# Third layer's attention of a four-layer cross-attention model: the values become the stationary operand, in four column blocks of 32

## The chip, the cores and the metric

The kernel runs on all 8 cores of one Trainium2 chip. Each core holds 4 of the 32 batch items (OWN = 4) and runs the same program; nothing is exchanged between cores inside the part that changes. The metric is the device time in microseconds of the slowest core. Lower is better.

## The reference, cut to what matters

The model has four layers, each an attention and a feed-forward block. The change lies in the third layer's attention, `_L2_xattn_ref`, which attends within the 128 tokens of an item:

```python
q, k, v = (x @ W).reshape(B, T, H, hd).transpose(0, 2, 1, 3)   # H = 16 heads, hd = 8, T = 128
attn = where(mask, 0, q @ k.T * scale)
attn = conv 3x3 of each head's 128x128 map with that head's own kernel
attn = where(mask, -inf, attn)
p = softmax(attn, axis=-1)
out = einsum('bhqk,bhkd->bhqd', p, v)       # the weighted sum that the change rewrites
return out.transpose(0, 2, 1, 3).reshape(B, T, D) @ proj_W + proj_b
```

## The kernel before, in words

Each engine's stream is written out by hand; semaphores (`l2x` holds those of this attention) order the engines. The third layer's attention runs as four **slots**, one for each of a core's items (`for s in range(OWN)`), and each slot in six steps `t` (`NCH` = 6), one for each chunk of three map blocks. In a slot the engines form a pipeline:

- TensorE (PE) makes `scores` of two chunks at a time (at odd `t`), `convolve` of chunk t-1 (three matmuls of 384 columns), and `turn_maps` of chunk t-3 (three transposes of 128x128).
- VectorE (DVE) does `keep` (mask and move to SBUF), then `less_max` of chunk t-1 (add the mask, find the maximum, subtract).
- ScalarE (ACT) does `turned_out` of chunk t-3 (PSUM to the turned probabilities `PT2`) and `exponential` of chunk t-1.
- GpSimd (POOL) builds the kernel bands (`taps`) and masked queries (`qM`) of later slots.

The probabilities of item s-1 are complete, turned, only at step 2 of slot s. So the weighted sum of item s-1, `attend(i, u, k)`, stands in slot s. `ATTEND = {3: (0,), 4: (1, 2), 5: (3,)}` gives the steps at which its four quarters run. A quarter is four heads; a head is one float32 matmul with the turned probabilities of the head as stationary operand (`PT2[:, u, h, :]`, 128x128) and `vaug[:, u, h, :]` as moving operand, which has 9 columns: 8 of the head's values and a column of ones that gives the softmax's sum. PE runs a float32 matmul as two records, each with its own weight load, so the 16 heads of an item are 32 records. The result lies with the 128 queries on partitions in PSUM bank 7 (`av7`). At step 0 of slot s+1 DVE's `normed` takes the reciprocal of the sums and multiplies, which gives `o`; PE turns `o` (`outputs`), ACT copies it, PE projects it (`project2`), and DVE adds it to `x` (`updated`). The last item's sum has no slot left: its four quarters run behind the loop, between `context_values` (fourth layer) and the second hidden unit `up2(0, 1)` of the third layer's feed-forward block.

The first layer's attention already has the other form, in its own `attend(b, half)`, `weighted` (ACT) and `outputs_back` (PE): the values of a head are the stationary operand, in a block of 32 columns of which the even head of a pair fills 0 to 8 and the odd head 9 to 17, and the probabilities stream through:

```python
for j in range(2):
    for t in range(4):
        h = 2 * (4 * half + t) + j
        m = mm(ps[VROWS * t:VROWS * (t + 1), 6, half * P:(half + 1) * P], vblk0[0:NT, b % 2, h, :],
               PT0[0:NT, b % 2, h, :], j == 0, j == 1)
```

There the contraction is over 77 context tokens, and successive matmuls go to four groups of 32 output partitions.

Of the kernel before, what the change touches and what calls it, by code (L numbers as in the profile page):

```python
# [13 lines left out]
ALU = mybir.AluOpType  # L14
# [8 lines left out]
P = 128  # L23
# [7 lines left out]
NH = 16  # L31
# [118 lines left out]
def build(nc, A, out):  # L150
    with ExitStack() as ctx:
# [79 lines left out]
        hT = sb("hT", [P, 2, P])  # L231
        vaug = sb("vaug", [P, 2, NH, HD + 1])
        smx = sb("smx", [P, 2, NH])
# [76 lines left out]
        def context_stage(n):  # L310
# [23 lines left out]
        l2x = book.stage(STEPS, stats=2, mv=2, veps=1, rstd=1, hn=2, hT_ps=2, hT=2, q_ps=2, qT=2, kT=2, qM=2, v_ps=2, v=2,  # L334
                         taps=2 * 5, s_ps=2 * NCH, keep=2 * NCH, conv_ps=2 * NCH, biased=2 * NCH, smax=2 * NCH,
                         s_sub=2 * NCH, p=2 * NCH, pt_ps=2 * NCH, pt_act=2 * NCH, av_ps=2, rden=2, o=2, oT_ps=2, oT=2,
# [14 lines left out]
        def carve_l0x(*shapes):  # L351
# [27 lines left out]

        A0, PT2, qM, qT2, kT2, negm, h1_1 = carve(  # L380
            (2, NBLK, KP), (2, NH, P), (2, GBLK, HG, RB), (2, P), (2, P), (GBLK, P), (4, 2 * P), end=FOLD_AT)
        taps, tap3, keepm = carve((2, NG * 3, P), (3, NG * 3, P), (GBLK, P), at=FOLD_AT)
# [119 lines left out]

        def normed_dve(e, s, i, u, av, hd, dst):

            s.wait(e, "av_ps", i, u + 1)
            e.reciprocal(rden[:, u, :], av[:, :, hd]).then_inc(s["rden"], 1)
            s.wait(e, "rden", i, u + 1)
            e.tensor_tensor(dst, av[:, :, 0:hd], over(rden[:, u, :], 2, hd), ALU.mult).then_inc(s["o"], 1)

        LN = ("stats", "mv", "veps", "rstd")  # L510
# [8 lines left out]

        def av_slot(u):  # L520
            return ps[:, 6 + u, 0:NH * (HD + 1)].rearrange("p (h d) -> p h d", h=NH)

        av7 = av_slot(1)

# [49 lines left out]
        PT_LAG = 3  # L574
        ATTEND = {3: (0,), 4: (1, 2), 5: (3,)}

# [137 lines left out]
        def _(e):  # L714
# [21 lines left out]
            def keys_in(g, h):  # L736

                if g == 0:
                    e.wait_ge(s_const, 6)
# [91 lines left out]
        def _(e):  # L831
# [104 lines left out]
            queries(0)  # L936
            e.wait_ge(s_const, 6)
            half_keys_in(e, 0, 1)
# [230 lines left out]
            gate(0, 0)  # L1169
            context_values()  # L1170
            outputs(STEPS - 1, 1)
            pipelined2(step)
# [58 lines left out]
        def _(e):  # L1231
# [509 lines left out]
            e.wait_ge(s_w["l2"], 16 * len(LOADS["l2"]))  # L1741
            e.wait_ge(s_pad, 2)
            def tokens(i, u):
# [101 lines left out]
            for s in range(OWN):  # L1845
                last = s == OWN - 1
                for t in range(NCH):
# [198 lines left out]
        def _(e):  # L2046
# [71 lines left out]
            e.wait_ge(s_const, 5)  # L2118

# [59 lines left out]

            back = ps[:, 6, 2 * P:4 * P].rearrange("q (p c) -> q p c", c=VROWS)[:, :, 0:2 * (HD + 1)].rearrange("q p (j d) -> q p j d", j=2)  # L2180

            def over_sums(b):
                l0x.wait(e, "ob_ps", b, 1)
                e.reciprocal(rden0[:, :, :], back[:, :, :, HD]).then_inc(l0x["rden"], 1)

            def normed(b):
                l0x.wait(e, "rden", b, 1)
                l0x.wait(e, "oT_ps", b - 1, 1)
                e.tensor_tensor(o0.rearrange("q (p j d) -> q p j d", p=NPAIR, j=2), back[:, :, :, 0:HD], over(rden0[:, :, :], 3, HD), ALU.mult)\
                    .then_inc(l0x["o"], 1)  # L2190
# [325 lines left out]
            l1f.wait_end(e, "xup")  # L2516
            e.wait_ge(s_masks, 2)
            def values(i, u):
                l2x.wait(e, "v_ps", i, u + 1)
                e.tensor_copy(vaug[:, u, :, 0:HD], quarter(6, 3).rearrange("p (h d) -> p h d", h=NH)).then_inc(l2x["v"], 1)  # L2520

# [17 lines left out]
            def normed(i, u):  # L2539
                normed_dve(e, l2x, i, u, av7, HD, o[:, u, :].rearrange("p (h d) -> p h d", h=NH))  # L2540

# [188 lines left out]
        def _(e):  # L2730
# [61 lines left out]
            e.memset(zeros_of_keys(1), 0.0).then_inc(s_vinit, 1)  # L2792
            e.wait_ge(s_const, 5)
            front_rstd(0)
# [222 lines left out]
```

## Time and profile before

| | us |
|---|---|
| median of 3 runs | 635.64 |
| lowest and highest | 634.51 and 636.18 |
| the profiled execution's own time | 633.39 |
| its span (core 3, the slowest; the others 621.0 to 628.7) | 631.6 |
| PE busy | 546.3 (86%) |
| DVE busy | 397.0 (63%) |
| ACT busy | 280.8 (44%) |
| POOL busy | 201.2 (32%) |

The profile is of one execution on the slowest core. The span runs from the first to the last instruction; 1.8 us lie around it. Busy shares are averages over stages that are limited by different things, so a change in one stage is read from that stage's timeline: what each engine does, how long it stood idle, and what released it. The third layer's attention lies between about 375 and 484 us of the span.

### The profile page before, as it was taken

Reading aid. Unit: us, or ns where it says so; the run is one execution under the profiler, and the core shown is the slowest. Engines: PE = TensorE matmul, PEld = TensorE weight load, DVE = VectorE, ACT = ScalarE, POOL = GpSimd, SP = SyncE. Lnnn points to the kernel's source line nnn. Section 1 sums busy time; section 2 is a strip of 40 time slices with the busy share of each in tenths; the row PEclk is TensorE's granted clock in tenths of the full one; section 3 lists DMA queues with packets and bytes.
Section 4 is the critical chain, followed back from the end, with each engine's and each line's share of the span. In section 5 each row is a group of like instructions: output and inputs, shape, how many; then the busy total and the mean of one; then the engine's idle time right before and its main releaser. Section 6 shows DMA issues by size and latency. Waiting matters only on the chain.

```text
span 631.6 us, 12667 instructions; the slowest of 8 cores (621.0 to 631.6 us)
## 1 busy us (share of the span) xinstructions
PE 546.3 (86%) x4567; PEld 427.8 (68%) x4567; DVE 397.0 (63%) x1182; ACT 280.8 (44%) x666; POOL 201.2 (32%) x319
## 2 busy tenths in 40 slices
PE   2699989999994878989888659999899998789898
PEld 1477758777872767886556545666577876589897
DVE  5669959899864864349578715765755554773311
ACT  2257857787771443355522041322332213455443
POOL 5446545756321110001732172534010163230000
PEclk9769979999995795979998687999997998799999
DMA  7734443333201162362000080000000000000000
GB/s 145 208 101 117 119 99 96 82 97 94 71 2 38 45 206 68 101 218 69 1 1 2 12 254 2 0 1 2 0 2 4 9 0 1 1 2 1 1 9 9
DMA packets 40263, 36.10 MB, mean 57 GB/s; under 512 B 7773, under 2 KB 33829, under 8 KB 40074
## 3 DMA queue, kind: packets, MB, share of 16 engines
q1 hardware_dynamic: 39770, 34.94, 20.3%
q8 instruction: 37, 0.61, 0.4%
q10 hardware_dynamic: 432, 0.36, 0.2%
q14 instruction: 24, 0.20, 0.1%
HBM read 24.79 MB, written 0.26 MB: 40 GB/s over the span
## 4 chain that ended last, share of the span: by engine, by line
PE 67%; DVE 14%; ACT 6%; issue 5%; DMA 3%; SPq 3%; POOL 3%; DVEq 0%; POOLq 0%; ACTq 0%
PE ps L1233 62%; PE ps L1237 5%; DVE arena L2476 3%; ACT arena L833 2%; DMA arena<-bfly_dn_dram 1%; DMA arena<-bfly_up_dram 1%; SPq L717 1%; DVE x L2443 1%; ACT arena L862 1%; DVE arena L2390 1%; DMA arena<-arena 1%; DVE arena L2282 1%; DVE arena L440 1%; POOL arena L2864 1%; SPq L461 1%
## 5 line engine op out<-in xcount | busy, mean ns | idle before, releaser
L1233 PE MATMUL ps<-arena 128*77 128x128 bf16 (+11 forms) x3500 | 389.7, 297 | 29.2 <-DVE arena L2479 8.5
L1233 PEld LDWEIGHTS ps<-arena 128*128 128x128 f32 (+7 forms) x3500 | 301.6, 152 | 93.5 <-issue 29.1
L911 ACT ACTIVATE arena<-ps 77x512 f32<-77x512 f32 x128 | 75.1, 591 | 36.2 <-PE ps L1233 34.8
L833 ACT ACTIVATE arena<-ps 128x128 f32<-128x128 f32 (+6 forms) x195 | 65.4, 364 | 50.0 <-PE ps L1233 26.1
L1237 PE MATMUL ps<-eye,arena 128*128 128x128 f32 (+3 forms) x294 | 55.8, 291 | 12.0 <-DVE arena L440 4.1
L2159 DVE TENSOR_REDUCE smx<-ps 128x6 f32<-128x462 f32 (+1 forms) x96 | 52.1, 572 | 8.6 <-PE ps L1233 7.9
L1237 PEld LDWEIGHTS ps<-eye,arena 128*128 128x128 f32 (+3 forms) x294 | 34.6, 145 | 33.5 <-issue 22.6
L1214 ACT ACTIVATE arena<-ps,b 128x256 f32<-128x256 f32 x64 | 26.8, 471 | 25.4 <-PE ps L1233 25.0
L2071 DVE SCALAR_TENSOR_TENSOR x<-ps,comb,x 128x128 f32<-128x128 f32 x32 | 9.6, 345 | 35.6 <-PE ps L1233 35.6
L2533 DVE TENSOR_TENSOR arena<-ps,arena 128x384 f32<-128x384 f32 x24 | 13.4, 557 | 28.2 <-PE ps L1233 28.1
L2476 DVE RECIPROCAL arena<-ps 128x512 f32<-128x512 f32 x8 | 26.8, 3345 | 5.4 <-PE ps L1233 5.4
L1233 PE MATMUL ps<-arena,w0x 128*128 128x256 f32 (+2 forms) x44 | 20.4, 556 | 9.9 <-DMA b<-b_dram 5.4
L446 POOL TENSOR_TENSOR veps<-mv,eps 128x2 f32<-128x2 f32 (+1 forms) x12 | 2.3, 194 | 81.9 <-DVE mv L434 81.8
L1233 PE MATMUL ps<-w0x,arena 128*77 128x128 f32 (+1 forms) x128 | 25.9, 320 | 2.8 <-DVE x L2195 0.6
L1125 ACT ACTIVATE arena<-arena 128x384 f32<-128x384 f32 x24 | 12.6, 525 | 33.6 <-DVE arena L2537 33.6
L1233 PE MATMUL ps<-hTall,arena 128*128 128x256 f32 x96 | 26.6, 412 | 0.9 <-ACT hTall L1056 0.9
L1115 ACT ACTIVATE arena<-ps 128x336 f32<-128x336 f32 (+1 forms) x40 | 12.3, 353 | 33.3 <-PE ps L1237 33.0
L1233 PEld LDWEIGHTS ps<-w0x,arena 128*77 128x77 f32 (+1 forms) x128 | 18.2, 182 | 10.8 <-ACT arena L833 7.8
L2864 POOL TENSOR_TENSOR arena<-band,kern 128x768 f32<-128x768 f32 x12 | 18.1, 1504 | 17.4 <-PE ps L1233 16.8
L1028 ACT ACTIVATE arena<-ps 128x258 f32<-128x258 f32 (+1 forms) x24 | 10.9, 456 | 26.0 <-PE ps L1233 25.6
L836 ACT ACTIVATE arena<-ps,b 128x256 f32<-128x256 f32 (+3 forms) x37 | 15.4, 461 | 13.1 <-PE ps L1233 13.1
L1155 ACT ACTIVATE arena<-ps 128x512 f32<-128x512 f32 (+1 forms) x16 | 8.7, 542 | 27.4 <-PE ps L1233 27.4
(279 smaller groups left out, 763.5 us busy)
## 6 DMA issues: line engine op xcount, KB each, us to landing
arena<-arena SPq DMA_DIRECT2D x96, 64.0 KB, 2.1
arena<-arena SPq DMA_DIRECT2D x54, 57.8 KB
arena<-w_dram SPq DMA_DIRECT2D x8, 256.0 KB, 3.4
arena<-w_dram SPq DMA_DIRECT2D x1, 2048.0 KB, 10.5
arena<-bfly_up_dram SPq DMA_DIRECT2D x7, 256.0 KB, 3.0
arena<-bfly_dn_dram SPq DMA_DIRECT2D x7, 256.0 KB, 2.9
x<-x_dram SPq DMA_DIRECT2D x3, 512.0 KB, 6.0
arena<-wkv_dram SPq DMA_DIRECT2D x1, 1024.0 KB, 8.5
```

The costliest lines, as they stand in the source:

```text
L833: e.activation(out_, in_, ACT.Copy).then_inc(s[name], 1)
L836: e.activation(out_, in_, ACT.Identity, bias=bias).then_inc(s[name], 1)
L911: e.activation(PT0[0:NT, b % 2, 4 * k:4 * k + 4, :].rearrange("p h q -> p (h q)"), ps[0:NT, st_bank(b, k), :], ACT.Exp, scale=HD ** -0.5). ...
L1115: a = e.activation(dst, src, ACT.Copy)
L1125: e.activation(m, m, ACT.Exp, scale=HD ** -0.5).then_inc(l2x["p"], 1)
L1214: a = e.activation(h1_3[:, n % 2, c, :], ps[:, 2 * (n % 2) + b, (c % 2) * 2 * P:(c % 2 + 1) * 2 * P], ACT.Relu, bias=b1_3[:, n, c:c + 1])
L1233: return e.matmul(o_, lhsT, rhs, start=start, stop=stop)
L1237: return e.transpose(o_, in_, eye[0:n, 0:n])
L2159: e.tensor_reduce(smx0[:, b % 2, 2 * p0:2 * p1], ps[:, k, 0:(p1 - p0) * 2 * NT].rearrange("p (h t) -> p h t", t=NT), AX.X, ALU.max)\
L2476: e.reciprocal(over_den[:, k, :], ps[:, 6 + k, :]).then_inc(l1x["rden"], 1)
L2533: e.tensor_tensor(m, chunk(2 + c % 2), negm[:, block:block + CH, :], ALU.add).then_inc(s["biased"], 1)
L2864: t(e.tensor_tensor(tap3[:, r].rearrange("p (g j) t -> p g j t", g=NG), over(over(band[:, r, :], 1, 3), 1, NG), over(kernels[:, bt(i, u), ...
```

## The change

- `vaug` grows from 9 to 32 columns a head (`VROWS`), zeroed, with the column of ones at 8 (even heads) or 17 (odd heads). DVE's memset of it at the kernel's start goes; POOL gets one memset of 128x1024 and two of 128x16, behind its work on the convolution kernels and ahead of the second layer's `rstd4_pool`. `values` on DVE writes with other strides (`values_in`).
- `attend` has two halves of eight heads, at steps 3 and 4 (`ATTEND = {3: (0,), 4: (1,)}`), with the values stationary and the probabilities moving, into partitions 32t to 32t+31 of bank 7. It also waits for the `o` of the item before.
- New on ACT: `weighted`, a 256-column copy of the sums from bank 7 to `o9_2`, at step 5 ahead of `turned_out`.
- New on PE: `outputs_back`, two transposes back into the other half of bank 7, at step 5 behind `turn_maps`.
- `normed` on DVE waits for these (`ob_ps`) instead of `av_ps`, and reads the layout that `back(7)` describes.
- Behind the loop, ACT's `weighted` stands behind `context_values`, and PE's `outputs_back` between `attend` and `up2(0, 1)`.

```diff
-        ATTEND = {3: (0,), 4: (1, 2), 5: (3,)}
+        ATTEND = {3: (0,), 4: (1,)}
...
+        def values_in(u):
+
+            own = vaug[:, u]
+            return bass.AP(own.tensor, own.offset, [list(own.ap[0]), [2 * VROWS, NPAIR], [VROWS + HD + 1, 2], [1, HD]])
...
+            def weighted(i, u):
+                l2x.wait(e, "av_ps", i, u + 1)
+                l2x.wait(e, "ob_ps", i, u)
+                copy(o9_2, ps[:, 7, 0:2 * P], l2x, "o9")
...
+                    if t == NCH - 1 and s:
+                        weighted(*of(s - 1))
                     for at in lagged(s, t, PT_LAG):
                         turned_out(*at)
...
                 s.wait(e, "v", i, u + 1)
-                for h in range(k * NH // 4, (k + 1) * NH // 4):
-                    m = mm(av7[:, h, :], PT2[:, u, h, :], vaug[:, u, h, :])
-                if k == 3:
+                s.wait(e, "o", i, u)
+                for j in range(2):
+                    for t in range(4):
+                        h = 2 * (4 * k + t) + j
+                        m = mm(ps[VROWS * t:VROWS * (t + 1), 7, k * P:(k + 1) * P], vaug[:, u, h, :], PT2[:, u, h, :], j == 0, j == 1)
+                if k == 1:
                     m.then_inc(s["av_ps"], 1)
+
+            def outputs_back(i, u):
+                l2x.wait(e, "o9", i, u + 1)
+                for half in range(2):
+                    m = turn(ps[:, 7, (2 + half) * P:(3 + half) * P], o9_2[:, half * P:(half + 1) * P])
+                m.then_inc(l2x["ob_ps"], 1)
...
                     for at in lagged(s, t, PT_LAG):
                         turn_maps(*at)
+                    if t == NCH - 1 and s:
+                        outputs_back(*of(s - 1))
...
-            for k in range(4):
+            for k in range(2):
                 attend(STEPS - 1, 1, k)
 
             c3.wait_end(e, "kall")
             c3.wait_end(e, "vall")
+            outputs_back(STEPS - 1, 1)
             up2(0, 1)
...
-            e.memset(vaug[:, :, :, :], 1.0).then_inc(s_const, 1)
...
+            e.memset(vaug[:, :, :, :], 0.0).then_inc(s_pad, 1)
+            e.wait_ge(s_pad, 1)
+            for j in range(2):
+                e.memset(vaug[:, :, :, :].rearrange("p u (k j) c -> p (u k) j c", j=2)[:, :, j, j * (HD + 1) + HD], 1.0).then_inc(s_pad, 1)
```

PE in the third slot, from the second part of `attend` (step 4) to the scores that end step 5. Before (`eye,arena` of three is `turn_maps`, 128x384 is `convolve`, 128x9 is `attend`):

```order
L1233 MATMUL ps<-vaug,arena 128x9 x8
L1233 MATMUL ps<-w2x,hT 128x128
L1233 MATMUL ps<-arena 128x384 x3
L1237 MATMUL ps<-eye,arena 128x128 x3
L1233 MATMUL ps<-vaug,arena 128x9 x4
L1233 MATMUL ps<-arena 128x384 x3
L1237 MATMUL ps<-eye,arena 128x128 x3
L1233 MATMUL ps<-arena 128x128 x6
```

Now (32x128 is `attend`):

```order
L1238 MATMUL ps<-arena,vaug 32x128 x8
L1238 MATMUL ps<-w2x,hT 128x128
L1238 MATMUL ps<-arena 128x384 x3
L1242 MATMUL ps<-eye,arena 128x128 x3
L1238 MATMUL ps<-arena 128x384 x3
L1242 MATMUL ps<-eye,arena 128x128 x5
L1238 MATMUL ps<-arena 128x128 x6
```

The eight heads of 9 columns at step 4 and the four between the turns and the convolution of step 5 are gone; eight matmuls into 32 partitions stand at step 4, and two transposes that wait for ACT's copy (`o9`) stand ahead of the next scores, which makes the three transposes there five.

ACT in the same slot, step 4's copies of a turned chunk (128x3x8x14) to step 5's exponential (128x3x128), with the semaphores waited for. Before:

```order
L1115 ACTIVATE arena<-ps 128x3x8x14 [waits pt_ps]
L1115 ACTIVATE arena<-ps 128x8
L1125 ACTIVATE arena<-arena 128x3x128 [waits s_sub]
L1115 ACTIVATE arena<-ps 128x3x8x14 [waits pt_ps]
L1125 ACTIVATE arena<-arena 128x3x128 [waits s_sub]
```

Now:

```order
L1117 ACTIVATE arena<-ps 128x3x8x14 [waits pt_ps]
L1117 ACTIVATE arena<-ps 128x8
L1127 ACTIVATE arena<-arena 128x3x128 [waits s_sub]
L830 ACTIVATE arena<-ps 128x256 [waits ob_ps,av_ps]
L1117 ACTIVATE arena<-ps 128x3x8x14 [waits pt_ps]
L1127 ACTIVATE arena<-arena 128x3x128 [waits s_sub]
```

The 128x256 copy stands behind the exponential of chunk 3 and ahead of the copies of the turned chunk 2.

PE behind the last slot, from `context_values` to the turn of `o`. Before:

```order
L1233 MATMUL ps<-w3x,ctxown 77x128 x4
L1233 MATMUL ps<-vaug,arena 128x9 x16
L1233 MATMUL ps<-arena 128x256 x4
L1237 MATMUL ps<-eye,o 128x128
L1233 MATMUL ps<-eye,cparts 24x128 x2
```

Now, with the semaphores waited for:

```order
L1238 MATMUL ps<-w3x,ctxown 77x128 [waits biased]
L1238 MATMUL ps<-w3x,ctxown 77x128 x3
L1238 MATMUL ps<-arena,vaug 32x128 [waits o,v,pt_act]
L1238 MATMUL ps<-arena,vaug 32x128 x7
L1238 MATMUL ps<-arena,vaug 32x128 [waits o,v,pt_act]
L1238 MATMUL ps<-arena,vaug 32x128 x7
L1242 MATMUL ps<-eye,arena 128x128 [waits o9,vall,kall]
L1242 MATMUL ps<-eye,arena 128x128
L1238 MATMUL ps<-arena 128x256 [waits h1]
L1238 MATMUL ps<-arena 128x256 x3
L1242 MATMUL ps<-eye,o 128x128 [waits o,xup]
```

The wait for ACT's `context_values` (`vall`) and its new copy (`o9`) now holds the two transposes, with `up2(0, 1)` (128x256) queued behind them.

## Rows read from the trace of the kernel before

**Rows 1.** The page, busy times and the chain that ended last.
```profile
PE 546.3 (86%) x4567; PEld 427.8 (68%) x4567; DVE 397.0 (63%) x1182; ACT 280.8 (44%) x666; POOL 201.2 (32%) x319
...
PE 67%; DVE 14%; ACT 6%; issue 5%; DMA 3%; SPq 3%; POOL 3%; DVEq 0%; POOLq 0%; ACTq 0%
```

**Rows 2.** Windows of core 3: length, busy (count) of PE, PEld, DVE, ACT, POOL, clock, DMA.
```profile
399.30:472.00 72.70, 67.63 (x398) 47.61 (x397) 45.31 (x94) 22.54 (x63) 25.21 (x15) 1.00 0.00 1
```

**Rows 3.** Timeline of PE, third slot: start, length, instructions, idle before.
```profile
436.24 1.95 PE L1233 MATMUL ps<-vaug,arena 128*128 128x9 f32 x16
438.04 0.47 PE L1233 MATMUL ps<-w2x,hT 128*128 128x128 f32 x2
438.35 2.10 PE L1233 MATMUL ps<-arena 128*128 128x384 f32 x6
440.29 0.49 PE L1237 MATMUL ps<-eye,arena 128*128 128x128 f32 x3
440.61 0.96 PE L1233 MATMUL ps<-vaug,arena 128*128 128x9 f32 x8
441.43 2.18 PE L1233 MATMUL ps<-arena 128*128 128x384 f32 x6
```

**Rows 4.** Groups of PE by form, from 380 to 480 us.
```profile
L1233 PE MATMUL ps<-vaug,arena 128*128 128x9 f32 x128 | 15.8, 257 | 1.9 <-ACT arena L1115 1.9
```

**Rows 5.** Groups of PE by form, from 60 to 200 us, first layer.
```profile
L1233 PE MATMUL ps<-arena 77*32 77x128 f32 x864 | 35.9, 283 | 0.9 <-ACT arena L911 0.9
```

**Rows 6.** Timeline of PE, first layer, one half of its weighting.
```profile
42.22 0.64 PE L1233 MATMUL ps<-arena 77*32 77x128 f32 x16
42.79 1.04 PE L1233 MATMUL ps<-arena,w0x 128*128 128x462 f32 x2
```

**Rows 7.** Timeline of ACT, an exponential of the third slot.
```profile
442.26 0.52 ACT L1125 ACTIVATE arena<-arena 128x384 f32<-128x384 f32 x1 [0.91 <-DVE arena L2537]
```

**Rows 8.** Timeline of ACT, a 256-column copy out of PSUM.
```profile
457.64 0.38 ACT L833 ACTIVATE hT<-ps 128x256 f32<-128x256 f32 x1 [0.38 <-PE ps L1237]
```

**Rows 9.** Timeline of PE, after the last slot.
```profile
471.74 1.89 PE L1233 MATMUL ps<-arena 128*128 128x256 f32 x8
...
474.89 3.85 PE L1233 MATMUL ps<-vaug,arena 128*128 128x9 f32 x32
478.60 3.46 PE L1233 MATMUL ps<-arena 128*128 128x256 f32 x8
...
484.56 4.55 PE L1233 MATMUL ps<-arena 128*128 128x128 f32 x16
...
489.37 2.89 PE L1233 MATMUL ps<-arena 128*128 128x128 f32 x16
```

**Rows 10.** Timeline of ACT, after the last slot.
```profile
474.77 1.28 ACT L1155 ACT_TABLE_LOAD   x1
476.06 0.60 ACT L1155 ACTIVATE arena<-ps 128x512 f32<-128x512 f32 x1
476.56 0.58 ACT L833 ACTIVATE arena<-ps 77x512 f32<-77x512 f32 x1
```

**Rows 11.** Timeline of DVE, after the last slot.
```profile
478.85 0.26 DVE L506 RECIPROCAL rden<-ps 128x16 f32<-128x16 f32 x1 [0.21 <-PE ps L1233]
```

**Rows 12.** Windows of core 3 after the last slot.
```profile
474.90:478.00 3.10, 3.10 (x31) 3.10 (x29) 2.69 (x13) 2.23 (x3) 0.00 (x0) 1.00 0.02 5
478.20:481.40 3.20, 3.20 (x11) 2.66 (x11) 1.51 (x6) 0.00 (x0) 0.00 (x0) 0.50 0.00 0
485.10:488.40 3.30, 3.30 (x12) 2.85 (x11) 1.45 (x4) 0.00 (x0) 0.69 (x1) 0.50 0.06 9
```

**Rows 13.** Groups of POOL, a memset of the same size.
```profile
L2788 POOL MEMSET arena<- 128x1024 f32 x1 | 1.0, 952 | 0.3 <-POOLq L3005 0.3
```

**Rows 14.** Timeline of POOL ahead of the second layer's attention.
```profile
250.94 0.57 POOL L2845 TENSOR_TENSOR rstd<-veps,nhalf 4x1 f32<-4x1 f32 x1
294.09 0.22 POOL L2833 TENSOR_TENSOR veps<-mv,eps 128x2 f32<-128x2 f32 x1 [42.59 <-DVE mv L2276]
```

More of the change, by code:

```diff
@@ L231, in build @@
         hT = sb("hT", [P, 2, P])
-        vaug = sb("vaug", [P, 2, NH, HD + 1])
+        vaug = sb("vaug", [P, 2, NH, VROWS])
         smx = sb("smx", [P, 2, NH])
@@ L334, in build @@
         l2x = book.stage(STEPS, stats=2, mv=2, veps=1, rstd=1, hn=2, hT_ps=2, hT=2, q_ps=2, qT=2, kT=2, qM=2, v_ps=2, v=2,
-                         taps=2 * 5, s_ps=2 * NCH, keep=2 * NCH, conv_ps=2 * NCH, biased=2 * NCH, smax=2 * NCH,
+                         taps=2 * 5, o9=2, ob_ps=2, s_ps=2 * NCH, keep=2 * NCH, conv_ps=2 * NCH, biased=2 * NCH, smax=2 * NCH,
                          s_sub=2 * NCH, p=2 * NCH, pt_ps=2 * NCH, pt_act=2 * NCH, av_ps=2, rden=2, o=2, oT_ps=2, oT=2,
@@ L378, in build @@
         hn1, hn2 = (over_den[:, k].rearrange("p (b d) -> p b d", b=OWN) for k in range(2))
-        A0, PT2, qM, qT2, kT2, negm, h1_1 = carve(
-            (2, NBLK, KP), (2, NH, P), (2, GBLK, HG, RB), (2, P), (2, P), (GBLK, P), (4, 2 * P), end=FOLD_AT)
+        A0, PT2, qM, qT2, kT2, negm, h1_1, o9_2 = carve(
+            (2, NBLK, KP), (2, NH, P), (2, GBLK, HG, RB), (2, P), (2, P), (GBLK, P), (4, 2 * P), (2 * P,), end=FFN_AT)
         taps, tap3, keepm = carve((2, NG * 3, P), (3, NG * 3, P), (GBLK, P), at=FOLD_AT)
@@ L501, in update_dve @@
                                    ALU.mult, ALU.add).then_inc(s["xup"], 1)
[L503 to L508, printed above, removed]
         LN = ("stats", "mv", "veps", "rstd")
@@ L518, in build, with back @@
         x_sc = ps[:, 0:4, 0:4 * NT].rearrange("p b (h t) -> p b h t", h=4)
-        def av_slot(u):
-            return ps[:, 6 + u, 0:NH * (HD + 1)].rearrange("p (h d) -> p h d", h=NH)
-        av7 = av_slot(1)
+        def back(bank):
+            return ps[:, bank, 2 * P:4 * P].rearrange("q (p c) -> q p c", c=VROWS)[:, :, 0:2 * (HD + 1)].rearrange("q p (j d) -> q p j d", j=2)
+        def values_in(u):
+            own = vaug[:, u]
+            return bass.AP(own.tensor, own.offset, [list(own.ap[0]), [2 * VROWS, NPAIR], [VROWS + HD + 1, 2], [1, HD]])
         def turned_group(g):
@@ L738, in keys_in @@
                 if g == 0:
-                    e.wait_ge(s_const, 6)
+                    e.wait_ge(s_const, 5)
                 if g == 1:
@@ L936, in _ @@
             queries(0)
-            e.wait_ge(s_const, 6)
+            e.wait_ge(s_const, 5)
             half_keys_in(e, 0, 1)
@@ L1170, in _ @@
             context_values()
+            weighted(STEPS - 1, 1)
             outputs(STEPS - 1, 1)
@@ L1741, in _ @@
             e.wait_ge(s_w["l2"], 16 * len(LOADS["l2"]))
-            e.wait_ge(s_pad, 2)
+            e.wait_ge(s_pad, 5)
             def tokens(i, u):
@@ L2114, in _ @@
             e.memset(nhalf[:, :], -0.5).then_inc(s_const, 1)
-            e.memset(vaug[:, :, :, :], 1.0).then_inc(s_const, 1)
             e.memset(eps[:, :], EPS).then_inc(s_const, 1)
             e.memset(ebase[:, :, :], math.e).then_inc(s_const, 1)
-            e.wait_ge(s_const, 5)
+            e.wait_ge(s_const, 4)
             def values(g):
@@ L2178, in shift_spread @@
                 e.tensor_copy(qrep[TROWS:P, (b // 2) % QRING, :, cols], over(shiftT[TROWS:P, :], 1, NPAIR)).then_inc(l0x["shift"], 1)
-            back = ps[:, 6, 2 * P:4 * P].rearrange("q (p c) -> q p c", c=VROWS)[:, :, 0:2 * (HD + 1)].rearrange("q p (j d) -> q p j d", j=2)
             def over_sums(b):
                 l0x.wait(e, "ob_ps", b, 1)
-                e.reciprocal(rden0[:, :, :], back[:, :, :, HD]).then_inc(l0x["rden"], 1)
+                e.reciprocal(rden0[:, :, :], back(6)[:, :, :, HD]).then_inc(l0x["rden"], 1)
             def normed(b):
@@ L2188, in normed @@
                 l0x.wait(e, "oT_ps", b - 1, 1)
-                e.tensor_tensor(o0.rearrange("q (p j d) -> q p j d", p=NPAIR, j=2), back[:, :, :, 0:HD], over(rden0[:, :, :], 3, HD), ALU.mult)\
+                e.tensor_tensor(o0.rearrange("q (p j d) -> q p j d", p=NPAIR, j=2), back(6)[:, :, :, 0:HD], over(rden0[:, :, :], 3, HD), ALU.mult)\
                     .then_inc(l0x["o"], 1)
@@ L2517, in _ @@
             e.wait_ge(s_masks, 2)
+            e.wait_ge(s_pad, 3)
             def values(i, u):
                 l2x.wait(e, "v_ps", i, u + 1)
-                e.tensor_copy(vaug[:, u, :, 0:HD], quarter(6, 3).rearrange("p (h d) -> p h d", h=NH)).then_inc(l2x["v"], 1)
+                e.tensor_copy(values_in(u), quarter(6, 3).rearrange("p (k j d) -> p k j d", k=NPAIR, j=2)).then_inc(l2x["v"], 1)
             def keep(i, u, c):
@@ L2539, in normed @@
             def normed(i, u):
-                normed_dve(e, l2x, i, u, av7, HD, o[:, u, :].rearrange("p (h d) -> p h d", h=NH))
+                l2x.wait(e, "ob_ps", i, u + 1)
+                e.reciprocal(rden0[:, :, :], back(7)[:, :, :, HD]).then_inc(l2x["rden"], 1)
+                l2x.wait(e, "rden", i, u + 1)
+                e.tensor_tensor(o[:, u, :].rearrange("p (k j d) -> p k j d", k=NPAIR, j=2), back(7)[:, :, :, 0:HD], over(rden0[:, :, :], 3, HD), ALU.mult)\
+                    .then_inc(l2x["o"], 1)
             def updated(i, u):
@@ L2792, in _ @@
             e.memset(zeros_of_keys(1), 0.0).then_inc(s_vinit, 1)
-            e.wait_ge(s_const, 5)
+            e.wait_ge(s_const, 4)
             front_rstd(0)
```

## The prediction

> **What bounds the kernel now.** I read the page first, for shares: PE is busy 546.3 of 631.6 us, and 67% of the chain that ended last runs through it [rows 1]. A share says nothing of one stage, so next the windows of slots two to four, the stretch in which the weighted sum stands: of 72.70 us PE is busy 67.63 (its weight loads, which run beside the matmuls, 47.61), DVE 45.31, ACT 22.54 and POOL 25.21, at a granted clock of 1.00 [rows 2]. PE bounds the slots. The others have room, and what PE no longer does there shortens the slot, unless a new wait takes its place. Then PE's timeline of one slot, for the price of what goes; then the first layer, which has the new form already, for the price of what comes; then the stretch behind the last slot, where ACT and the clock come in.
>
> **The weighting itself.** Before, sixteen records (eight heads, two records each) run from 436.24 to the next instruction at 438.04, 1.80 us, and eight records from 440.61 to 441.43, 0.82 us [rows 3]. The first quarter, at step 3, is of the latter kind. A slot pays 0.82 + 1.80 + 0.82 = 3.44 us on PE, 0.11 us a record, though only 9 columns move: what is paid is the load of 128x128 probabilities. In the new form the same 32 records load 32 columns and move 128. In the first layer sixteen such records take from 42.22 to 42.79, 0.57 us, or 0.036 us each [rows 6], so a slot would pay 2 x 0.57 = 1.14 us. The groups by form say the same in another measure, tails included: 15.8 us for four items now, 3.95 each [rows 4], against 35.9 for 27 items there, 1.33 each [rows 5]. What the first layer doesn't show is a contraction over all 128 rows; it has 77. The nearest row for the worst is a record with a full 128-column load and 128 columns moving that shares the array with nobody: two of them from 438.04 to 438.35, 0.155 us each [rows 3]. The best is the 0.036. I take 0.036, since blocks of 32 columns, the order of blocks and the moving size are the first layer's; only the rows differ. Removed less added: 3.44 - 1.14 = 2.30 us.
>
> **The way back.** Two transposes are added a slot. Three run from 440.29 to 440.61, 0.11 each [rows 3]: 0.22 us. They wait for ACT's copy, which stands behind the exponential of chunk 3, and that follows the convolution of chunk 3 through three DVE operations. Counted from that convolution's end at 440.29, the exponential runs from 442.26 to 442.78 [rows 3, 7], 2.49 us behind it; the copy of 256 columns takes 0.38 [rows 8], less an overlap of about 0.1, so `o9` is there after some 2.8 us. PE needs meanwhile 0.32 for the turns, 1.94 for a convolution (438.35 to 440.29) and 0.32 for the next turns [rows 3]: 2.6 us. It waits some 0.2, 0.25 with the semaphore. Bounds: no wait, if the copy is a little earlier; 1.0 us, if the exponential comes late in a slot with other DVE work. Queued behind the wait are the next slot's six scores, and behind them DVE's `keep`; DVE is then still at `less_max` of chunk 4, so this wait is paid once. Per slot: 2.30 - 0.22 - 0.25 = 1.83 us, and for three slots **5.5 us**.
>
> What costs nothing: the ACT copy, 0.38 us a slot in an engine that is busy 22.54 of 72.70 us [rows 2]; it delays the copies of turned chunk 2 by at most itself, and their turns end after it anyway. `normed` has the same two DVE operations over as many elements; its wait moves from `av_ps` to `ob_ps`, and stands behind `less_max` of chunk 4, which ends later than the transposes. The extra wait of `attend` for `o` is for a value of step 0, three steps back. POOL's memset of 1024 elements is priced at 0.952 us [rows 13], with two tiny ones, and POOL stands idle 42.59 us there [rows 14]; without that cover it would be 1.3 us at most. DVE's small memset at the start goes ahead of loads that PE waits for; I give it nothing. PE's wait for the last turned chunk ahead of the first heads, 1.9 us in three slots [rows 4], stays as it is.
>
> **Behind the last slot** there is less to win. Before, the 32 records run from 474.89, and `up2(0, 1)` starts at 478.60 [rows 9]. Now they would be through at 474.89 + 1.14, about 476.1. But the transposes stand ahead of `up2(0, 1)`, and ACT has first its table load (to 476.05), the gate (from 476.06) and `context_values` (476.56 to 477.14) [rows 10]; then the copy, to about 477.45, and 0.22 of transposes: `up2(0, 1)` starts near 477.65. Gain **0.95 us** in place of 2.3, with PE idle for 1.3. DVE's part is safe: it comes to `normed` at 478.64 (0.21 of idle ends at 478.85) [rows 11], with or without the change, and `o` is ready by about 479.3, before `up2(0, 1)` ends.
>
> **The clock.** `up2(0, 1)` is eight records of 256 columns, like those at 471.74. These took 1.89 us, the same work at 478.60 took 3.46 [rows 9]. The windows say why: from 474.90 to 478.00, while the 9-column records ran without a gap, the clock was still 1.00; from 478.20 to 481.40 it was 0.50, that is 1.2 GHz in place of 2.4 [rows 12]. PE was busy all of the first window by its records. The second half-rate stretch, 485.10 to 488.40 [rows 12], costs as much again: 4.55 us for sixteen records against 2.89 for sixteen like them [rows 9], 1.66 us. Inside the slots, where the same records come at most sixteen in a row between denser work, the clock stays at 1.00 [rows 2]. So I take the long run of 9-column records as what brings the first fall, and expect it to go: 3.46 - 1.89 = **1.57 us**. Against it speaks the new idle time of 1.3 us. The second fall I leave: the waits before it are untouched. (The Trainium skill, TensorE: Matmul & The Clock Gate, Part 1, has the clock gated by how busy the array has recently been; by busy time alone the first fall would have no reason here, and would stay, so that the sum would be 1.57 us less. The trace agrees with the rule only if a 9-column record counts for little.)
>
> Sum: 5.5 + 0.95 + 1.57 = 8.0 us. The profiled execution took 633.39 us, so 625.4 by its own time; it is 2.25 below the median of the runs, 635.64, and against that I forecast **627.6 us**.
>
> **The rivals.**
> - *The clock falls all the same*, through the idle time before the transposes: 5.5 + 0.95 = 6.45, 629.2 us. For it: half-rate stretches that follow idle time do occur, as the second. Chance 0.22.
> - *Both falls go*: 8.0 + 1.66 = 9.7, 625.9 us. For it: the second comes 3.7 us after the first ended and may hang on it. Chance 0.13.
> - *The new wait takes more*: ACT's copy comes 1.0 us late in each of four places instead of 0.25, so 3.0 us less: 630.6 us. Against it: DVE, behind which the exponential stands, is busy 45.31 of 72.70 us [rows 2]. Chance 0.07.
> - *Slower: the four column blocks don't run beside each other when all 128 rows contract.* The place is `attend`, on PE; the price is 32 records x 0.155 = 4.96 us [rows 3]. A slot then pays 4.96 + 0.47 - 3.44 = 2.0 us more, three make 6.0; behind the last slot attend, copy and transposes take 4.96 + 0.35 + 0.22 = 5.5 in place of 3.71, 1.8 more: 643.4 us. It decides from (3.44 - 0.47) / 32 = 0.093 us a record on. Against it: 0.036 in the first layer, over 77 of the 128 rows. Chance 0.05, with 0.02 more for a price between that ends near no change.
>
> Beside the last: the Trainium skill (TensorE: Matmul & The Clock Gate, Part 3) says that a weight load overlaps with running matmuls only where the row group differs, and all of these share their rows. By it the loads would be exposed and the change would lose, much as in the last rival. The first layer's records share their rows too and start every 0.036 us, so there the trace disagrees.
>
> **How the numbers follow.** The forecast has 0.51: with the rivals 0.22, 0.13, 0.07, 0.05 and 0.02 that makes 1. A measurement of this kernel tells about 0.3%, 1.9 us, from no change. Faster by more: the first four, 0.93. Within: 0.03, with some of the last rival's milder forms. Slower: 0.04. The range goes from 624.0, both falls gone and runs a little lucky (the cores of one execution spread over 10 us), to 632.0, the larger wait with a fall that stays; the slower cases are left out.
>
> **What would show it.** Right: the 32x128 records in about 1.1 to 1.3 us an item; a wait of PE for ACT's copy of 0.2 to 0.3 us before the transposes in three slots and of about 1.3 behind the last; slots shorter by 1.8 us each; one half-rate stretch less around `up2(0, 1)`, on core after core. Wrong: records 0.09 us apart or more; a PE wait near 1 us at step 5; DVE's `normed` waiting for `ob_ps`; or the clock falling at a new place.

## The result, and the profile after

The changed kernel took **626.31 us** (median of 4 runs, 624.70 to 629.34), the kernel before 635.64 on the same chip: a ratio of 0.9848, with a 95% interval of 0.9812 to 0.9884. In some executions of any of these kernels, such as a fourth one of the kernel before at 684.4 us, the cores of a die show a lower clock and all is slower; no median, range or ratio here counts them. The forecast was 627.6, in a range of 624.0 to 632.0. The profiled execution took 626.45 us, by its slowest core, 6; before it was core 3.

The page's busy times and chain:

```profile
span 624.6 us, 12686 instructions; the slowest of 8 cores (612.3 to 624.6 us)
...
PE 533.0 (85%) x4575; PEld 413.8 (66%) x4575; DVE 398.2 (64%) x1181; ACT 282.3 (45%) x670; POOL 201.7 (32%) x322
...
PE 64%; DVE 15%; ACT 6%; issue 5%; DMA 4%; SPq 3%; POOL 3%; DVEq 0%; POOLq 0%; ACTq 0%
```

PE lost 13.3 us of busy time [rows 1], with eight records more, and 3 points of the chain. Where in the program it went shows in a stretch that every core has (called **the stretch** from here on): from the first `attend` of a slot (407.39 on core 3 before, 410.86 on core 6 now) to the turn of `cparts` in the tail's middle (506.36, and 500.30 now). It took 98.97 us and takes **89.44**, 9.53 less. This is the measure used below, since it is the same on core after core to 0.02 us where the clock behaves alike, while the start of the stretch scatters over the cores (399.5 to 407.4 before, 398.2 to 410.9 now):

```
kernel            the stretch on the eight cores, us
before            5 cores 98.83 to 98.98, 3 cores 97.04 to 97.06
after             8 cores 89.42 to 89.44
```

The slots first. PE's timeline on core 6, from the first half of the third slot's `attend`:

```profile
433.12 0.65 PE L1238 MATMUL ps<-arena,vaug 128*32 128x128 f32 x16 [0.62 <-ACT arena L1117]
433.69 0.71 PE L1238 MATMUL ps<-hT,w2x 128*128 128x128 f32 x4
...
437.47 0.65 PE L1238 MATMUL ps<-arena,vaug 128*32 128x128 f32 x16
438.04 0.49 PE L1238 MATMUL ps<-w2x,hT 128*128 128x128 f32 x2
...
440.63 2.10 PE L1238 MATMUL ps<-arena 128*128 128x384 f32 x6
442.57 1.00 PE L1242 MATMUL ps<-eye,arena 128*128 128x128 f32 x5
443.50 3.07 PE L1238 MATMUL ps<-arena 64*128 64x128 f32 x18
...
455.51 0.65 PE L1238 MATMUL ps<-arena,vaug 128*32 128x128 f32 x16 [0.62 <-ACT arena L1117]
456.74 0.49 PE L1242 MATMUL ps<-eye,hn 128*128 128x128 f32 x2 [0.59 <-DVE hn L440]
```

and those rows of core 3 in the kernel before that [rows 3] leaves out:

```profile
431.57 1.06 PE L1233 MATMUL ps<-vaug,arena 128*128 128x9 f32 x8 [0.62 <-ACT arena L1115]
432.48 0.69 PE L1233 MATMUL ps<-hT,w2x 128*128 128x128 f32 x4
...
443.45 0.49 PE L1237 MATMUL ps<-eye,arena 128*128 128x128 f32 x3
443.87 3.07 PE L1233 MATMUL ps<-arena 64*128 64x128 f32 x18
...
455.88 1.06 PE L1233 MATMUL ps<-vaug,arena 128*128 128x9 f32 x8 [0.62 <-ACT arena L1115]
457.11 0.49 PE L1237 MATMUL ps<-eye,hn 128*128 128x128 f32 x2 [0.17 <-DVE hn L440]
```

A half of `attend`, sixteen records, runs from 437.47 to 438.04, 0.57 us; before, its counterpart took 1.80 [rows 3]. At 442.57 three turns of `turn_maps` and the two of `outputs_back` stand in one row of five, 0.93 us to the scores at 443.50. In the line of 456.74 stands a wait that the prediction does not have: PE comes to the turns of `hn` 0.59 us before DVE has written it; before, it was 0.17. ACT's copy meanwhile, `442.71`:

```profile
442.71 0.37 ACT L830 ACTIVATE arena<-ps 128x256 f32<-128x256 f32 x1
```

and the two groups of PE by form, from 370 to 480 us, which hold all four items:

```profile
L1238 PE MATMUL ps<-arena,vaug 128*32 128x128 f32 x128 | 4.9, 278 | 1.9 <-ACT arena L1117 1.9
...
L1242 PE MATMUL ps<-eye,arena 128*128 128x128 f32 x80 | 13.3, 275 | 1.7 <-ACT arena L830 1.5
```

4.9 us for 128 records in place of 15.8 [rows 4]. Of the 1.7 us of idle time ahead of turns 1.49 are the tail's, so the profile shows little of the waits at step 5. The row of five shows them better: it takes 0.93 us to the next scores, where the three turns alone took 0.42 before (443.45 to 443.87). The way back costs 0.51 a slot, and as two turns are 0.22 of it, the wait is some 0.29.

The tail, PE's timeline:

```profile
472.93 1.08 PE L1238 MATMUL ps<-arena,vaug 128*32 128x128 f32 x32
475.50 0.41 PE L1242 MATMUL ps<-eye,arena 128*128 128x128 f32 x2 [1.49 <-ACT arena L830]
475.75 1.89 PE L1238 MATMUL ps<-arena 128*128 128x256 f32 x8
...
479.85 0.37 PE L1238 MATMUL ps<-partsT,of_expert 24*128 24x256 bf16 x2 [0.93 <-DVE x L2565]
480.15 2.89 PE L1238 MATMUL ps<-arena 128*128 128x128 f32 x16
...
500.30 0.28 PE L1238 MATMUL ps<-eye,cparts 128*24 128x128 bf16 x2 [1.19 <-DVE cparts L2598]
```

and ACT's:

```profile
472.72 1.28 ACT L1159 ACT_TABLE_LOAD   x1
474.01 0.60 ACT L1159 ACTIVATE arena<-ps 128x512 f32<-128x512 f32 x1
474.50 0.85 ACT L830 ACTIVATE arena<-ps 77x512 f32<-77x512 f32 x2
```

`up2(0, 1)`, at 475.75, takes 1.89 us, not 3.46, and the first sixteen records of the experts (480.15) 2.89, not 4.55 [rows 9]. PE stands 1.49 us for ACT's copy, the second of two at 474.50, behind table load and gate. The windows of the tail (columns as in [rows 12]) have the granted clock at 1.00, 2.4 GHz, throughout, where it was 0.50 twice:

```profile
470.00:476.00 6.00, 4.51 (x57) 3.90 (x56) 3.95 (x19) 4.15 (x9) 0.00 (x0) 1.00 0.02 4
476.00:482.00 6.00, 4.92 (x29) 3.64 (x28) 5.33 (x17) 0.77 (x2) 1.02 (x3) 1.00 0.02 3
482.00:488.00 6.00, 6.00 (x37) 4.73 (x36) 2.67 (x5) 1.75 (x4) 0.00 (x0) 1.00 0.06 8
```

So it is on all eight cores: none has a half-rate stretch there. Before, every core had one that began 3.3 to 4.3 us behind the start of the last `attend`, at the run's end, and cores 0, 2, 3, 4 and 6 a second one, behind PE's wait for DVE's `x` (0.92 us). The five are the ones with the long stretch in the table, 1.8 to 1.9 us longer. Of this 1.66 is the second fall; their first fall also came earlier, 3.3 to 3.9 us behind the start of `attend`, against 4.2 to 4.3 on the other three.

The 9.53 us, step by step, on the slowest cores: slots two and three are 1.92 shorter each (24.18 and 24.31 from `attend` to `attend`, now 22.26 and 22.39), the fourth 1.59 (19.01, now 17.42), the last `attend` to `up2(0, 1)` 0.89 (3.71, now 2.82), the first fall 1.57, the second 1.66. That sums to 9.55.

### The profile page after: what moved, and what is told of

Read it like the earlier page. It is cut to its first block, busy times and chain, and to the rows that moved or that the text cites. A ratio compares the mean times of both kernels' runs of the same rounds, so it can differ in the third digit from the quotient of the medians.

```text
span 624.6 us, 12686 instructions; the slowest of 8 cores (612.3 to 624.6 us)
## 1 busy us (share of the span) xinstructions
PE 533.0 (85%) x4575; PEld 413.8 (66%) x4575; DVE 398.2 (64%) x1181; ACT 282.3 (45%) x670; POOL 201.7 (32%) x322
## 4 chain that ended last, share of the span: by engine, by line
PE 64%; DVE 15%; ACT 6%; issue 5%; DMA 4%; SPq 3%; POOL 3%; DVEq 0%; POOLq 0%; ACTq 0%
PE ps L1238 59%; PE ps L1242 5%; DVE arena L2490 3%; ACT arena L830 2%; DMA arena<-bfly_dn_dram 2%; DMA arena<-bfly_up_dram 1%; DVE x L2457 1%; ACT arena L859 1%; SPq L461 1%; DVE arena L2404 1%; SPq L714 1%; DMA arena<-arena 1%; DVE arena L2296 1%; DVE arena L440 1%; POOL arena L2887 1%
## 5 line engine op out<-in xcount | busy, mean ns | idle before, releaser
L830 ACT ACTIVATE arena<-ps 128x128 f32<-128x128 f32 (+6 forms) x199 | 66.8, 364 | 50.2 <-PE ps L1238 25.6
L1242 PE MATMUL ps<-eye,arena 128*128 128x128 f32 (+3 forms) x302 | 58.1, 294 | 13.9 <-DVE arena L440 4.4
L1242 PEld LDWEIGHTS ps<-eye,arena 128*128 128x128 f32 (+3 forms) x302 | 35.9, 146 | 36.6 <-issue 23.4
L1238 PEld LDWEIGHTS ps<-hTall,arena 128*128 128x128 f32 x96 | 18.0, 204 | 4.1 <-ACT hTall L1053 1.2
```

The costliest lines, as they stand in the source:

```text
L830: e.activation(out_, in_, ACT.Copy).then_inc(s[name], 1)
L1238: return e.matmul(o_, lhsT, rhs, start=start, stop=stop)
L1242: return e.transpose(o_, in_, eye[0:n, 0:n])
```

## The experiments

Kernels e1 to e4 ran on one chip, e6 to e9 on another, e5 on a third, each beside the kernel before, whose medians there were 633.94, 636.95 and 636.53 us. Ratios are to that kernel, so a ratio, and not a time, is to be set beside what was expected. Their intervals are 2 to 4 us wide to either side, so the stretch, which is read to 0.02 us, carries the argument. The half-rate stretches of the clock were read per core from the granted clock.

### One part alone: the slots

The new form in the three slots, the old one behind the last. Both layouts of the values exist, and a set `NEW` chooses:

```diff
+        NEW = [0, 1, 2]
...
+                if 2 * i + u not in NEW:
+                    for h in range(4 * k, 4 * k + 4):
+                        m = mm(av7[:, h, :], PT2[:, u, h, :], vold[:, u, h, :])
```

> Items 0 to 2 are weighted in the new form, the last item in the old one (its own 9-column tile). Theory: the three slots give 1.92 us each, less 0.42 of a new wait, 5.3 us in all, and the clock falls twice around up2(0, 1) as before, because the long run of 32 records with 9 columns is back: 635.9 - 5.3 = 630.6 us, half rate on all eight cores behind the run. Rival (the falls went for another reason, such as where PE's work now lies in time): no half rate there, 627.4 us.

Measured: a ratio of 0.9896 (0.9840 to 0.9952), from only two executions of this kernel, 627.48 and 627.35 us. The stretch shows why no single number comes out: 91.76 and 91.78 on two cores, 93.1 and 93.2 on two and 95.9 on four. All eight had the clock fall. On six it fell 2.5 to 3.0 us into the run of 9-column records and stayed down for 7 us or for 14; on cores 3 and 5 it fell only at the later place, behind the wait for `x`, and for 3.4. Half rate right behind the run on all eight cores, as expected, did not come. Core 1, PE and then windows:

```profile
466.18 4.22 PE L1249 MATMUL ps<-vold,arena 128*128 128x9 f32 x32
470.26 3.76 PE L1249 MATMUL ps<-arena 128*128 128x256 f32 x8
```

```profile
466.30:469.00 2.70, 2.70 (x27) 2.70 (x26) 2.32 (x12) 2.12 (x3) 0.00 (x0) 1.00 0.02 6
469.25:482.50 13.25, 12.28 (x39) 8.84 (x38) 5.56 (x18) 0.77 (x2) 1.01 (x3) 0.50 0.02 4
```

The slots gave what the theory says, and a little more: from the first `attend` to the last it took 67.50 us before and takes 61.97, 5.53 less on every core, where 5.3 was expected. The thin run at the end keeps its fall on six cores of eight, longer than before.

### One part alone: the last item

The same kernel with `NEW = [3]`.

> Items 0 to 2 in the old form, the last item in the new one. Theory: up2(0, 1) starts about 0.9 us earlier after its attend, no core falls to half rate there, which gives 1.6 and 1.7 us: 635.9 - 4.2 = 631.7 us, although the slots are as before. Rival: the falls hang on the slots' shorter run and stay: 635.0 us. With e1 it should add up to the whole change: the two gains sum to 9.5 us.

Measured: 0.9944 (0.9914 to 0.9974), median 630.66. The stretch is 94.95 on five cores and 96.61 on three. No core fell behind the last `attend`; three (4, 6 and 7) fell at the later place, for 3.4 us, which cost them 1.66. So the last item's change alone removes the first fall on eight cores of eight, and the second is then there on some and not on others. The two gains, 1.04% and 0.56%, sum to 1.60%, beside the whole change's 1.52% above and 1.96% in a later comparison (below): within their intervals the parts add up.

### Thin or dense work in the same place

Two kernels put extra records behind the changed kernel's last `attend`, thrown away, so both do work that isn't part of the computation. The thin ones have 9 columns moving and a full load:

```diff
+            for h in range(NH):
+                mm(ps[:, 4, h * (HD + 1):(h + 1) * (HD + 1)], PT2[:, 1, h, :], vaug[:, 1, h, 0:HD + 1])
```

> The changed kernel, and behind the last item's attend sixteen more float32 matmuls (32 records) of the old kind: 128x128 probabilities stationary, 9 columns moving, results thrown away. Both theories: up2(0, 1) starts about 1.9 us later (3.6 us of records, less the 1.5 us of waiting that they fill). Theory (a long run of thin records brings the fall): half rate comes back around up2(0, 1) on nearly every core, 1.6 to 3.3 us more: 629.8 to 631.5 us. Rival (the fall came with waits or with the place): clock stays at 1.00, 628.2 us.

The dense ones have 128 columns moving:

```diff
+            for h in range(12):
+                mm(quarter(4, h % 4), PT2[:, 1, h, :], PT2[:, 1, h, :])
```

> The same place and nearly the same length as e3, but twelve float32 matmuls with 128 columns moving (24 records of about 0.155 us, 3.7 us), thrown away. Theory (thin records bring the fall): no half rate, only about 2.0 us later: 628.3 us. Rival (added length or time of PE work in that place brings it): half rate as in e3, 629.9 to 631.6 us.

Measured, thin: 0.9912 (0.9870 to 0.9954), three executions, 628.04 to 629.07. All eight cores fell, five (0, 1, 3, 5, 7) right behind the thin run and three (2, 4, 6) at the later place. The stretch is 92.9 to 93.1 on seven cores and 95.6 on core 0, where the clock stayed down for 10 us; the longer run alone is 2.04 of it (4.86 us from the last `attend` to `up2(0, 1)` in place of 2.82). The fall is back, on most cores where it used to be. Core 3, one of the five, PE and then windows:

```profile
470.16 1.08 PE L1238 MATMUL ps<-arena,vaug 128*32 128x128 f32 x32
471.17 3.74 PE L1238 MATMUL ps<-vaug,arena 128*128 128x9 f32 x32
...
475.01 3.08 PE L1238 MATMUL ps<-arena 128*128 128x256 f32 x8
```

```profile
472.00:475.25 3.25, 3.25 (x31) 3.23 (x31) 1.55 (x9) 0.58 (x2) 0.00 (x0) 1.00 0.00 0
475.75:478.75 3.00, 2.95 (x10) 1.77 (x8) 0.79 (x3) 0.40 (x2) 0.00 (x0) 0.50 0.00 0
```

Measured, dense: 0.9916 (0.9880 to 0.9952), median 627.12. No core fell behind the dense run, but all eight did behind the wait for `x`, so that the theory, no half rate at all, missed. The dense run was also shorter than meant: 2.79 us to the next row, where the thin one took 3.74. Core 5:

```profile
469.25 1.08 PE L1238 MATMUL ps<-arena,vaug 128*32 128x128 f32 x32
470.26 2.94 PE L1238 MATMUL ps<-arena 128*128 128x128 f32 x24
...
477.37 0.37 PE L1238 MATMUL ps<-partsT,of_expert 24*128 24x256 bf16 x2 [0.92 <-DVE x L2568]
477.67 4.42 PE L1238 MATMUL ps<-arena 128*128 128x128 f32 x16
```

```profile
473.00:478.00 5.00, 3.92 (x24) 2.71 (x24) 3.33 (x11) 0.77 (x2) 0.17 (x2) 1.00 0.00 0
479.00:482.00 3.00, 3.00 (x8) 1.92 (x6) 0.68 (x3) 0.00 (x0) 0.00 (x0) 0.50 0.05 8
```

The stretch is 92.25 to 92.31 on all cores: 89.44, plus 1.19 by which `up2(0, 1)` starts later, plus 1.64, a fall's price. The two together separate the places. What stands directly behind the last `attend` makes the first fall: thin records do on five cores, dense ones on none, no records on none (that a dense run as long as the thin one would bring none is not shown). The second fall is another matter: with dense work ahead it came on eight of eight, 0.4 to 1.5 us behind the end of the wait.

### The old run in two pieces

In the kernel before, `context_values`, eight full records, stands in the middle of the 32:

```diff
-            context_values(w3x)
-            for k in range(4):
-                attend(STEPS - 1, 1, k)
+            for k in range(2):
+                attend(STEPS - 1, 1, k)
+            context_values(w3x)
+            for k in range(2, 4):
+                attend(STEPS - 1, 1, k)
```

> The kernel before, with context_values (eight records of 128 columns, 0.87 us) put between the second and the third quarter of the last item's attend, so that its 32 thin records no longer run in one piece. Theory (the fall right behind the run comes from the run in one piece): that fall goes on most cores, 1.6 us, less a wait of 0.6 for the last turned chunk: 634.9 us, or less by 1.7 where the later fall goes too. Rival (it is the number of thin records that counts): all eight cores fall within 5 us of the run's start as before, and the time is 636.5 us.

Measured: 1.0023 (0.9972 to 1.0074). Core 6:

```profile
478.09 1.92 PE L1233 MATMUL ps<-vaug,arena 128*128 128x9 f32 x16 [0.67 <-issue]
...
480.79 2.20 PE L1233 MATMUL ps<-vaug,arena 128*128 128x9 f32 x16
482.84 3.76 PE L1233 MATMUL ps<-arena 128*128 128x256 f32 x8
```

The fall comes all the same, within the second piece on all eight cores, as the rival has it, and lasts up to 14 us. The stretch is 102.2 on six cores where it was 99.0 at most. Eight full records between the halves don't help; what matters is not that the 32 are in one piece.

### The order of the blocks

The changed kernel writes each of four 32-row blocks once with the even heads and then once with the odd ones. Here each block gets both its heads one behind the other:

```diff
-                for j in range(2):
-                    for t in range(4):
+                for t in range(4):
+                    for j in range(2):
```

> The changed kernel with the loops of attend swapped: the two heads of a block of 32 columns (four records) stand one behind the other, where before two records of a block were followed by another block. Theory (the small price comes from blocks that run beside each other): 0.06 to 0.107 us a record in place of 0.036, so 0.8 to 2.3 us more an item and 3 to 9 us in all, 629 to 635 us. Rival (32 columns are cheap in any order, because loads are short): 0.036 us a record and 626.3 us.

Measured: 0.9825 (0.9763 to 0.9887), from three executions, and the rival's price. The group of `attend` in that kernel, from 370 to 480 us:

```profile
L1238 PE MATMUL ps<-arena,vaug 128*32 128x128 f32 x128 | 5.1, 278 | 1.9 <-ACT arena L1117 1.9
```

5.1 us in place of 4.9, the stretch 89.53 in place of 89.44. A second write to the block just written costs 0.02 us in a half, no more. That the records stand so close does not come from alternating the blocks. In both kernels they start in fours, with 0.11 us from one four to the next, whether a four writes two blocks or one.

### ACT's copy behind the turned maps

ACT's `weighted` stands behind `turned_out` at step 5, the PE part unchanged in kind (the transposes follow the turns of the maps):

```diff
-                    if t == NCH - 1 and s:
-                        weighted(*of(s - 1))
                     for at in lagged(s, t, PT_LAG):
                         turned_out(*at)
+                    if t == NCH - 1 and s:
+                        weighted(*of(s - 1))
```

> The changed kernel with ACT's copy at step 5 behind the copies of turned chunk 2 instead of ahead of them. Theory (PE's wait before the transposes is set by ACT's order): the wait grows from 0.25 to about 1.0 us in each of three slots, 2.2 us in all, 628.5 us. Rival (the wait is set by the exponential alone, or hidden): no change, 626.3 us.

Measured: 0.9882 (0.9825 to 0.9938), from three executions. The wait is there, and in every slot:

```profile
442.08 0.44 PE L1242 MATMUL ps<-eye,arena 128*128 128x128 f32 x2 [0.83 <-ACT arena L830]
```

```profile
L1242 PE MATMUL ps<-eye,arena 128*128 128x128 f32 x80 | 13.3, 275 | 4.0 <-ACT arena L830 4.0
```

The idle time of the group is 4.0 us, not 1.7, and the stretch 91.69 on seven cores, 2.25 more than the changed kernel's (93.36 on the eighth, with a fall at the later place). The place of that one copy in ACT's order is worth 2.25 of the change's 9.5 us.

### The two waits moved away

The slots' transposes stand behind the next item's scores. Behind the last slot ACT copies the sums ahead of `context_values`, and PE turns them back ahead of its wait for those values:

```diff
                     elif t % NG == 1 and not last:
                         scores(*of(s + 1), 0)
+                    if t == NCH - 1 and s and not last:
+                        outputs_back(*of(s - 1))
...
             gate(0, 0)
-            context_values()
             weighted(STEPS - 1, 1)
+            context_values()
```

> The changed kernel with the new waits moved off PE's path: in slots two and three the two transposes stand behind the next item's first scores, and behind the last slot ACT's copy stands ahead of context_values and PE's transposes ahead of the wait for it. Theory: no wait before the transposes in two slots, 0.25 us each, and up2(0, 1) starts 0.3 us earlier: 0.8 us less, 625.5 us, too little for the clock of the runs and to be read from the trace. Rival: DVE's normed now waits for the transposes and keep behind it comes late, so that PE waits at step 0 instead: 626.3 us or up to 1 us more.

and the change itself once more:

> The changed kernel itself, once more, beside the others. It asks how often the later fall of the clock (behind PE's waits after up2(0, 1)) comes: it was on none of eight cores in its first profile, on three of eight with the same last item in e2, and on five of eight before. Theory: it is a matter of chance in each execution, so some cores show it here, and the time stays within 626 to 629 us. Rival: the change removes it, no core shows it. Right behind attend no core should fall by either.

Measured: 0.9824 (0.9780 to 0.9867), median 625.75, beside 0.9804 (0.9762 to 0.9847), median 625.11, for the change. Neither kernel had a core that fell behind `attend` or at the later place, so for the change the rival held, and not the theory of chance. PE in the former:

```profile
L1242 PE MATMUL ps<-eye,arena 128*128 128x128 f32 x80 | 13.3, 275 | 1.0 <-ACT arena L830 0.9
```

```profile
470.23 1.08 PE L1238 MATMUL ps<-arena,vaug 128*32 128x128 f32 x32
472.24 0.44 PE L1242 MATMUL ps<-eye,arena 128*128 128x128 f32 x2 [0.93 <-ACT arena L830]
472.76 1.97 PE L1238 MATMUL ps<-arena 128*128 128x256 f32 x8
```

The stretch is 88.66 to 88.69 on all cores, 0.77 less than the change's 89.43: a third of a microsecond in each of the first two slots, and 0.10 in the tail. In the tail `up2(0, 1)` starts 2.53 us behind `attend` in place of 2.82, but two thirds of that return by the first turn of `cparts` (4.65 us behind `attend`, 4.75 in the change). The time doesn't tell the two kernels apart: what can be had from the waits that the change adds is 0.77 us, 0.12%.

## Why the prediction was right, and where not

**The weighting itself** was right: 0.57 to 0.58 us a half, as forecast, with all 128 rows contracting. The nearest row was the first layer's, although only 77 rows contract there. The rule of the Trainium skill (TensorE: Matmul & The Clock Gate, Part 3), that a load overlaps with running matmuls only where the row group differs, is again not what these records do: each loads into the same 128 rows, and sixteen of them take 0.57 us. (0.036 us each is a mean; they start in fours.) The slower rival fell with it.

**The way back** was right in its place. The wait was some 0.3 us where the forecast has 0.25: 0.29 by the row of five, and 0.33 that e8 takes out of each of two slots. A slot is 1.92 shorter all the same, not 1.83, because the sum priced what goes too low in two places. The first quarter, at step 3, took 0.91 us (431.57 to 432.48) and not 0.82, and the convolution behind the last quarter took 2.02 (441.43 to 443.45), where its counterpart now takes 1.94 (440.63 to 442.57). The larger wait of the rival did not come; e7 shows what makes one, ACT's order, and its price, 0.75 a slot. (The rival counted four places at that price; behind the last slot the sum already had a wait of 1.3, so there were three.)

**The fourth slot** gave 1.59, not 1.83: "what is late next" has an entry there that the prediction missed. The turns of `hn` stand right behind the first part of `attend`, whose row was 1.06 us long and is 0.65, and DVE's normalisation comes no sooner. The wait was 0.17 us and is 0.59, so what PE saves at step 3 there is lost. In slots two and three other records stand there.

**Behind the last slot** was right: 0.89 for 0.95, a wait of 1.49 for 1.3.

**The first fall** went as forecast, on eight cores of eight, 1.57 us on the slowest, and e1 to e4 show that the run of 9-column records is what brings it: with such a run at the end the clock fell there on eight cores (before), six (e1) and five (e3), without one on none (after, e2, e4, and e6 to e9). Which cores it spares in e1 and e3 is taken up below. The Trainium skill's rule (TensorE: Matmul & The Clock Gate, Part 1), a gate that goes by how busy the array has been, agrees if a 9-column record counts for little: by its records PE was as busy in the thin run as anywhere.

**The second fall** is the step that failed: "The second fall I leave: the waits before it are untouched." The waits are indeed untouched (0.93 us before and after), and the fall is gone on every core, which was the rival given 0.13. That is 1.66 us on the slowest core, and why the result lies 1.3 below the forecast. Why it went is settled only in part. The rival had it hang on the first fall. Against that stand e4, where the first is gone and the second comes on eight cores, and e2, where it comes on three. For a link stands that in the kernels with the new form everywhere, and nothing behind it, one core in 40 had it (e7's core 4). What differs between e2 and the changed kernel in that place is only the slots, tens of microseconds earlier.

What the slots change is when PE gets there. On every core the clock last rises from half rate 20.4 to 21.5 us ahead of the stretch, at a time of each core's own. In every kernel where the cores differ, this one time sorts them:

| kernel | the core falls | us from that rise to the start of the stretch |
|---|---|---|
| before | twice | 20.76 to 21.36 (5 cores) |
| before | once | 20.39 to 20.46 (3) |
| e2 | at the later place | 20.51 to 20.73 (3) |
| e2 | at neither place | 20.84 to 21.36 (5) |
| e7 | at the later place | 20.53 (1) |
| e7 | at neither place | 20.72 to 21.48 (7) |
| e3 | at the later place | 20.45 to 20.73 (3) |
| e3 | right behind the thin run | 20.84 to 21.46 (5) |
| e1 | in the thin run, for 14 us | 20.39 to 20.56 (4) |
| e1 | in the thin run, for 7 us | 20.76 and 20.84 (2) |
| e1 | at the later place only | 21.33 and 21.51 (2) |

So which cores fall, where, and for how long is not chance: it goes by when the work comes, counted from the clock's last rise; differences of a few tenths of a microsecond decide. The new slots bring the last `attend` from 67.50 to 62.07 us behind the first, and that PE so comes to the later place at another moment can explain why e2 has the fall on three cores and the changed kernel on none. e7, with the same work behind the slots but 2.3 us later, has it on one. This is argued from the cores and not shown for the kernels: no run here moves the start alone or varies the wait itself.

**The sum.** 5.43 for 5.5 in the slots, 0.89 for 0.95, 1.57 for 1.57, and 1.66 for nothing. That the slots come so near is in part luck, 0.09 more in each of two against 0.24 less in the fourth. In the profiled executions the slowest core's span shrank by 7.0 us only, the medians by 9.3: core 6 began the stretch 3.5 us later than core 3 did before. That start moves by several microseconds from core to core and from one execution to the next (its mean over the cores is 402.8 before, 405.0 after, 403.2 to 405.3 in the eight other kernels with the changed start, and 404.6 in e5, which has the old one), so whether the change costs something ahead of it can't be read from these runs.

## What to carry to other kernels

When a matmul moves a handful of columns against a full load, price the swap by a row that has the new shape, wherever in the program it stands: its order and its distance held to a hundredth of a microsecond, though only 77 rows contracted there against 128. Look at the granted clock behind long runs of thin records, because removing the run gives back more than the run; and read it on all cores, since a fall that some cores have and some don't is not a term that a forecast can take as fixed: a change that moves the work in time can take it away or bring it. When an engine's records get shorter, the next wait to grow is the one with the smallest margin behind them: look for a row with a short idle time, like the 0.17 us here.

## What the hardware showed that I had not expected

- A half-rate stretch does not have one length. In the tail before, each was 3.4 us on every core; with the same thin run in the kernel with new slots it was 7 us on two cores and 14 on four, and up to 14 with the run in two pieces.
- Extra dense work ahead of `up2(0, 1)`, with 24 records in 2.94 us, was followed by a fall on all eight cores, 8.6 to 9.6 us behind the start of the last `attend`; without it no core of the changed kernel fell.
- 32 records of 32 columns by 128 in one piece take 1.01 us to the next form (470.16 to 471.17 in e3), and a half of sixteen takes 0.57. Two halves apart so cost 0.13 us more than one piece, which is an estimate of what one more passage between this form and others costs.
- On which cores of one kernel the clock falls, and for how long, is sorted by a single time, that from its last rise ahead of the slots, with no overlap in five kernels (the table above).
